# Wo stage of a two-layer graph network: rows and x loaded in four groups instead of 25 tiles

**Trace summary.** How to read it: one execution, slowest core, us unless ns; L and a number is a source line. 1 busy time by engine, 2 the same in 40 slices (tenths; PEclk the granted TensorE clock), 3 DMA queues, 4 the chain that set the end, 5 groups by cost and what they waited for, 6 DMA issues and landing times.

```text
span 2083.5 us, 24030 instructions
## 1 busy us (share of the span) xinstructions
PE 1647.6 (79%) x5635; PEld 953.1 (46%) x5635; DVE 1426.9 (68%) x2720; ACT 949.2 (46%) x3673; POOL 1148.4 (55%) x1322
## 2 busy tenths in 40 slices
PE   0388873078989888898988984777599999999998
PEld 0133331056666666666666663333244444444443
DVE  9899997788888898888988881444433444433441
ACT  6111110349999999999999993222000000000000
POOL 2000000278788887878878750000677777777772
PEclk9999996589999999999999996899799999999999
DMA  3212212264656556565565621333677777777773
GB/s 126 55 62 73 64 61 81 80 187 137 191 161 189 166 164 189 159 192 165 167 179 163 194 90 39 112 118 109 199 212 220 213 219 210 211 216 216 219 204 103
DMA packets 129602, 318.42 MB, mean 153 GB/s; under 512 B 38126, under 2 KB 38376, under 8 KB 129446
## 3 DMA queue, kind: packets, MB, share of 16 engines
q0 software_dynamic: 70240, 229.93, 38.2%
q1 hardware_dynamic: 59206, 86.80, 13.5%
HBM read 280.81 MB, written 35.86 MB: 152 GB/s over the span
## 4 chain that ended last, share of the span: by engine, by line
PE 33%; DVE 29%; DMA 20%; issue 13%; SPq 2%; DVEq 1%; ACT 0%; another core or an unknown queue 0%; POOL 0%; PEld 0%; POOLq 0%; ACTq 0%
PE sums L710 10%; PE wide L738 8%; PE wide L666 7%; DMA nodes<-x 7%; DMA node<-h2tab 6%; PE sums L801 6%; DMA out<-node 5%; DVE arena L940 4%; DVE arena L939 4%; DVE nodes L1228 2%; DVE nodes L1174 1%; DVE node L1117 1%; DVE nodes L1219 1%; DVE q_win L1035 1%; DVE q_win L1033 1%
## 5 line engine op out<-in xcount | busy, mean ns | idle before, releaser
L534 ACT ACTIVATE nodes<-arena,nodes 128x64 f32<-128x64 f32 x2840 | 682.7, 332 | 0.3 <-PE sums L710 0.3
L449 POOL DMA_INDIRECT arena<-ktab,idx x425 | 426.2, 1003 | 179.7 <-issue 113.1
L449 POOL DMA_INDIRECT arena<-h2tab,idx x425 | 448.2, 1054 | 137.5 <-issue 133.5
L666 PE MATMUL wide<-w_sb,node 128*125 128x512 f32 x1000 | 476.2, 626 | 39.6 <-DVEq L1051 36.1
L710 PE MATMUL sums<-nodes,oh 128*125 128x260 f32 x1768 | 462.1, 404 | 43.1 <-DVE nodes L1174 43.1
L710 PEld LDWEIGHTS sums<-nodes,oh 128*125 128x125 f32 x1768 | 338.5, 196 | 118.4 <-DVE nodes L1174 54.7
L801 PE MATMUL sums<-arena,oh 128*125 128x512 f32 x850 | 374.6, 599 | 8.5 <-DMA arena<-h2tab,idx 8.5
L738 PE MATMUL wide<-q_win,node 125*128 125x512 bf16 x1275 | 311.6, 382 | 8.3 <-issue 8.3
L666 PEld LDWEIGHTS wide<-w_sb,node 128*125 128x125 f32 x1000 | 192.9, 199 | 269.4 <-issue 257.1
L614 ACT ACTIVATE node<-wide 128x500 f32<-128x500 f32 x51 | 29.1, 586 | 582.5 <-PE wide L787 582.3
L1219 DVE TENSOR_TENSOR nodes<-wide,arena 128x1024 f32<-128x1024 f32 (+1 forms) x225 | 258.6, 1158 | 12.7 <-PE wide L738 12.0
(11 more groups left out here) (185 smaller groups left out, 1235.1 us busy)
## 6 DMA issues: line engine op xcount, KB each, us to landing
node<-node_tab SPq DMA_DIRECT2D x27, 531.2 KB
q_win<-qtab SPq DMA_DIRECT2D x26, 375.0 KB
qtab<-q_win SPq DMA_DIRECT2D x25, 375.0 KB
arena<-ktab,idx POOLq DMA_INDIRECT x425, 5.8
arena<-h2tab,idx POOLq DMA_INDIRECT x425, 4.6
node<-h2tab SPq DMA_DIRECT2D x26, 250.0 KB
nodes<-x SPq DMA_DIRECT2D x1, 6250.0 KB
ktab<-node SPq DMA_DIRECT2D x25, 250.0 KB
```

What stands on the lines that cost most here:

```text
L449: gp.indirect_dma_start(rows[:, b, t, :], None, tab, bass.IndirectOffsetOnAxis(ap=idx[:, b, t:t + 1], axis=0)).then_inc(s["rows_in"][b][PA ...
L534: last = act.activation(msgs[:, t, h // HH, h % HH * DH:(h % HH + 1) * DH], rows[:, 1 - b, t, h * DH:(h + 1) * DH], ACT.Copy, scale=den_in ...
L666: last = pe.matmul(out, ncol[:, b, c, :], w_sb[:, w, c, :], start=start and c == 0, stop=stop and c == KC - 1)
```

**Starting point.**

| what | before |
|---|---|
| median of three runs | 2084.33 us |
| profiled execution, its span | 2085.38 us, 2083.5 us |
| last matmul of the attention sums ends | 1270.3 us |
| store of the last window issued | 1274.03 us |
| chunk table's store, issued | 1280.14 us |
| first load of a tile's x issued | 1287.79 us |
| VectorE's first tile of the Wo stage | 1304.98 us |
| VectorE's last tile of the Wo stage | 1457.24 us |
| store of h, issue to landing | 3.5 us (median of 25) |
| last stage's first gather | 1469.16 us |
| TensorE, VectorE, ScalarE, GpSimd busy | 79%, 68%, 46%, 55% of the span |

**Task.**

```python
# N = 3125 nodes, 512 features, 50000 edges (src, dst)
h = relu(layernorm(x))
q, k = h @ Wq + bq, h @ Wk + bk                    # eight heads
scores = sum(q[src] * k[dst])                      # per edge and head
attn = softmax of scores over the edges of one src
att = segment_sum(attn * k[dst], src)              # attention stage
x = x + att @ Wo + bo                              # the Wo stage
h = relu(layernorm(x))
agg = segment_sum(h[src], dst) / max(deg, 1)       # last stage
out = x + h @ W1.T + b1 + agg @ W2.T + b2
```

**Patch.** Rows and x come in four groups of 2, 6, 8 and 9 tiles. Each group is loaded by two DMAs for the rows and two for x, of 112 and 13 partitions. The rows go to the arena, which the attention stage has finished with, in a place of their own for every tile, so no load waits for TensorE. The chunk table's store and the last stage's two first chunk loads are issued before the last two windows' stores, rows of groups 0 and 1 around the first of these, x of group 0 behind the issue of the second. TensorE and VectorE wait for a group at its first tile. TensorE waits for ScalarE's copy of alpha at the end of the attention stage.

```diff
+        attn_rows = arena[0:WIN, 0:NW * D].rearrange("p (t d) -> p t d", t=NW)
...
-        load3 = [sem("load3_0"), sem("load3_1")]
+        GROUPS = [(0, 2), (2, 6), (8, 8), (16, 9)]
+        ROW_PARTS = [(0, 112), (112, WIN)]
...
-            def store_window(n, made, stored):
+            def store_window(n, made, stored, meanwhile=lambda: None):
 
                 row = sp.value_load(chunk_i[0:1, 0, 1, bass.ds(n, 1)], min_val=0, max_val=N - WIN)
                 hold(sp, "sp", at["out_ready"], made)
                 sp.dma_start(attn_tab[bass.ds(row, WIN), :], win_out[:, :]).then_inc(at["store"], 16)
+                meanwhile()
                 hold(sp, "sp", at["store"], stored * 16)
                 sp.sem_inc(at["out_free"], 1)
...
+            def load_attn(n):
+                t0, k = GROUPS[n]
+                tab = attn_tab[t0 * WIN:(t0 + k) * WIN, :].rearrange("(t p) d -> p t d", p=WIN)
+                for p0, p1 in ROW_PARTS:
+                    sp.dma_start(attn_rows[p0:p1, t0:t0 + k, :], tab[p0:p1, :, :]).then_inc(attn_in[n], 16)
+
+            def load_x(n):
+                t0, k = GROUPS[n]
+                tab = io["x"][t0 * WIN:(t0 + k) * WIN, :].rearrange("(t p) d -> p t d", p=WIN)
+                for p0, p1 in ROW_PARTS:
+                    sp.dma_start(x_sb[p0:p1, t0:t0 + k, :], tab[p0:p1, :, :]).then_inc(x_again[n], 16)
+
             def attend_last(g, b, i):
                 sp.wait_ge(at["pk_in"][1 - b], (i + b) * 80 + 80)
-                for n in range(LAG):
-                    store_window(g + n, g + n + 1, g + n + 1)
+                store_table(1)
+                sp.wait_ge(stored_keys[1], 16)
+                hold(sp, "sp", at["pk_free"], g + 3)
+                for n in range(2):
+                    load_chunk(1, ag, n, n)
+                sp.wait_ge(tail_ready, TT // 4)
+                sp.wait_ge(act_tail_ready, CT - TT)
+                store_window(g, g + 1, g + 1, lambda: load_attn(0))
+                load_attn(1)
+                store_window(g + 1, g + 2, g + 2, lambda: load_x(0))
...
             sp.dma_start(bias[0][:, :], io["bo"].partition_broadcast(WIN)).then_inc(bias_in, 16)
-
-            store_table(1)
-            sp.wait_ge(stored_keys[1], 16)
+            for n in range(1, len(GROUPS)):
+                if n >= 2:
+                    load_attn(n)
+                load_x(n)
+
             count1 = chunk_count(sp, 1)
-            for b in range(2):
-                load_chunk(1, ag, b, b)
-
-            def load_attn(t, b, i):
-                hold(sp, "sp", s3["row_free"], t + 1)
-                sp.dma_start(nrow[:, b, :], attn_tab[bass.ds(t * WIN, WIN), :]).then_inc(load3[b], 16)
-                sp.dma_start(x_sb[:, bass.ds(t, 1), :].rearrange("p a d -> p (a d)"), io["x"][bass.ds(t * WIN, WIN), :]).then_inc(load3[b], 16)
-
-            pairs(sp, NW, load_attn)
...
                 pe.wait_ge(q_in[b], i * 16 + 16)
+                hold(pe, "pe", alpha_ready, g + 2)
...
             def wo_cols(t, b, i):
-                pe.wait_ge(load3[b], i * 32 + 32)
-                to_cols(t, b, s3)
+                for n, (t0, k) in enumerate(GROUPS):
+                    if t == t0:
+                        pe.wait_ge(attn_in[n], 16 * len(ROW_PARTS))
+                to_cols(t, b, s3, attn_rows[:, t, :])
...
+                for n, (t0, k) in enumerate(GROUPS):
+                    if t == t0:
+                        dve.wait_ge(x_again[n], 16 * len(ROW_PARTS))
                 dve.tensor_tensor(xt, xt, win_out[:, :], ALU.add).then_inc(s3["step"], 1)
```

More of the change, by code:

```diff
@@ L185, in node_sems @@
             return {n: sem(f"{p}_{n}") for n in ("turn_ready", "turn_free", "col_ready", "sum_ready", "sum_free", "out_ready", "out_free", "step", *more)}
-        s1, s3, s5 = node_sems("qk", "row_ready", "q_step"), node_sems("wo", "row_free", "q_step"), node_sems("fin", "row_free")
+        s1, s3, s5 = node_sems("qk", "row_ready", "q_step"), node_sems("wo", "q_step"), node_sems("fin", "row_free")
         store1 = [sem("store1_0"), sem("store1_1")]
-        load3 = [sem("load3_0"), sem("load3_1")]
+        GROUPS = [(0, 2), (2, 6), (8, 8), (16, 9)]
+        ROW_PARTS = [(0, 112), (112, WIN)]
+        assert GROUPS[2][0] <= NW - 2 and GROUPS[-1][0] + GROUPS[-1][1] == NW
+        attn_in = [sem(f"attn_in{n}") for n in range(len(GROUPS))]
+        x_again = [sem(f"x_again{n}") for n in range(len(GROUPS))]
         store4 = [sem("store4_0"), sem("store4_1")]
@@ L206, in chunk_sems @@
             s["rows_free"] = [sem(f"{p}_rows_free{n}") for n in range(len(PARTS))]
-            for n in ("store", "kept", "last_step"):
-                s[n] = sem(f"{p}_{n}")
+            last = "store" if p == "at" else "kept"
+            s[last] = sem(f"{p}_{last}")
             return s
@@ L625, in _ @@
         def _(pe):
-            for s in (s3, s5):
-                pe.sem_inc(s["row_free"], 2)
+            pe.sem_inc(s5["row_free"], 2)
             for s in (s1, s3, s5):
@@ L655, in turn_keys, with to_cols @@
                     last.then_inc(keys_turned[j], 1)
-            def to_cols(t, b, s):
+            def to_cols(t, b, s, src):
                 pe.wait_ge(s["turn_free"], t + 1)
                 for c in range(KC):
-                    last = pe.transpose(turn[b][:, c * WIN:(c + 1) * WIN], nrow[:, b, c * 128:(c + 1) * 128], ident[0:WIN, 0:WIN])
+                    last = pe.transpose(turn[b][:, c * WIN:(c + 1) * WIN], src[:, c * 128:(c + 1) * 128], ident[0:WIN, 0:WIN])
                 last.then_inc(s["turn_ready"], 1)
@@ L673, in qk_cols @@
                 pe.wait_ge(s1["row_ready"], t + 1)
-                to_cols(t, b, s1)
+                to_cols(t, b, s1, nrow[:, b, :])
             def qk(t, b, i):
@@ L769, in wo_cols @@
             def wo_cols(t, b, i):
-                pe.wait_ge(load3[b], i * 32 + 32)
-                to_cols(t, b, s3)
+                for n, (t0, k) in enumerate(GROUPS):
+                    if t == t0:
+                        pe.wait_ge(attn_in[n], 16 * len(ROW_PARTS))
+                to_cols(t, b, s3, attn_rows[:, t, :])
             def wo(t, b, i):
                 pe.wait_ge(s3["col_ready"], t + 1)
-                pe.sem_inc(s3["row_free"], 1)
                 pe.wait_ge(s3["sum_free"], t + 1)
                 product(wide[b][0:WIN, 0:D], b, 0).then_inc(s3["sum_ready"], 1)
-            ahead(pe, NW, 1, wo_cols, wo)
+            wo_cols(0, 0, 0)
+            for t in range(NW):
+                if t + 1 < NW:
+                    wo_cols(t + 1, (t + 1) % 2, (t + 1) // 2)
+                wo(t, t % 2, t // 2)
             count1 = chunk_count_after(pe, 1)
```

**Estimate beforehand.** The prediction took the projection stage as bound by chained loads, 6.4 us a tile, then by TensorE at 4.0 us. The last tile starting 78 us earlier, less 5 us, gave 2084 - 73 = 2011 us, range 1997 to 2032 us.

**Outcome.** New time over old: 0.969, so faster.

The kernel after takes 2019.25 us (median of 8 runs, 2014.24 to 2025.07), against 2084.28 us of the kernel before on the same chips (8 runs, 2079.35 to 2090.41). The ratio is 0.969, 95% interval 0.9672 to 0.9709: 65 us less. The profiled execution has a span of 2017.3 us.

What follows compares the result with a forecast made beforehand.

Steps and rivals of the forecast that it cites:

- Faster, in the Wo stage: Projection stage of 25 tiles: its last tile starts 78 us earlier, less 5 us; chance of faster 0.97.
- The way to the other side: Projection stage: large loads slow h's stores to over 9 us, tiles take over 6.4 us, 2085 to 2095 us; slower 0.02.
- Why the stage was slow: Projection stage: each tile's loads wait for an earlier tile's buffer, an unbroken chain of about 6.4 us a tile.
- the row with a third of the engines: Profile row: one load of x over 125 partitions at 128 GB/s, cited to show supply is quick enough.
- supply of 61 us: Projection stage: 12.8 MB of rows and x load in about 61 us, far below TensorE's 100 us.
- early start: Start of projection stage: loads no longer wait for the last store, VectorE's first tile at 1283 us, was 1305 us.
- The pace: Projection stage: TensorE sets some 4.0 us a tile, so VectorE's last tile starts 24 x 4.0 us after its first.
- 5 us for slow stores and a low clock: Projection stage: 5 us taken off the gain for h2's stores sharing engines with large loads and a low clock at first.

**Why the prediction was right, and where it was off.**

**Faster, in the Wo stage: right.** It was forecast at 2011 us (range 1997 to 2032) and came to 2019.25 us, against 2084.28 us. The way to the other side that the prediction thought strongest, stores of h so slow that the stage loses everything, had the right mechanism and too low a threshold. It put the break-even at landings of over 9 us. In the kernel after, stores that landed in 8.2 us made pairs of tiles 10.7 us apart, 2.5 us more than the landing, so 6.4 us a tile would need some 10.3 us (an estimate from these rows), and for all 25 tiles. The stores took 8 to 9 us only while the large loads were in flight, up to about 1334 us, and the median of all 25 was 2.7 us.

**Why the stage was slow: half right, and this is the main cause.** The prediction read the 6.4 us a tile as a chain in which every load waits for an earlier tile, and counted the removal of that chain as the gain. The chain was there. What made its links long was that a load over 125 partitions used 5 of the 16 DMA engines: the busy share beside such loads was 0.31 to 0.33, at 115 to 128 GB/s, where 5/16 is 0.31. With the chain kept and each load only cut into 112 and 13 partitions, the kernel took 2033.05 instead of 2085.35 us, 52 us less, where the whole change brought 65. The same cut at 115 took 2088.92 against 2085.87 us, no gain. The prediction had the row with a third of the engines in hand, and used it only to show that supply would suffice. Its supply of 61 us for the 12.8 MB goes by the 211 GB/s of a load over 128 partitions. Over 125 partitions, at 127 GB/s, it is 101 us, no less than the 100 us that TensorE was given for the 25 tiles. It gave no reason why the new loads would have the faster rate. They have it because of the cut at 112, which the prediction never mentions: with the groups kept and the cut left out the kernel took 2043.44 us, outside the range. That the forecast stayed inside it here is in part luck.

The Trainium skill, page "DMA: Bandwidth & Descriptors", section "Why a DMA increments its semaphore by 16 and not by 1", gives the rule, which holds for DMAs issued by SyncE: the engines used are the largest number up to 16 that divides the slowest dimension of both sides. That makes 5 of 125 and of 115, and 16 of 112. Both cuts and the busy shares agree with it. For some direct copies issued by GpSimd the section names an exception on trn2 that spreads them over all 16. The store of h agrees, as the kernel after shows for one store with no load beside it, 0.91 of the engines busy:

```profile
1366.50:1367.00 0.50, 0.50 (x3) 0.24 (x2) 0.33 (x2) 0.04 (x1) 0.00 (x0) 1.00 0.91 213
```

**Groups and the arena: worth less than thought, once the loads are fast.** With split loads, the kernel with groups and a late start took 2031.72 us, the kernel with one tile's loads in flight 2033.05 us, too close to tell apart. In the first of these VectorE waited 14.3 us for stores of h to land, in the second not at all, so what the groups gained in supply may have been lost to the stores; no run separates the two there. On five engines free issue matters more: groups and early start without the split took 2043.44 us, 42 us less than before. The shares are therefore not a plain sum. In the order split, groups, early start they are 52, about 1 and 12.5 us.

**The early start: right in kind, its size mis-sized.** VectorE's first tile was put at 1283 us and came at 1288.54. Two things made these 5.5 us. TensorE's first product, begun at 1279.34 us at half the clock (granted clock 0.52 from 1279.3 to 1282.5 us), was done only at about 1284.5 us. VectorE then waited 4 us more for the load of the bias bo. That load was issued at 1282.82 us, after the last window's store had landed, and took 5.70 us. The prediction did not ask what else the first tile needs. In its own sum the late first tile is most of the 8 us by which the gain was overrated. But that does not say that loading bo sooner would give them back. With four h buffers VectorE waited just as long for bo, and TensorE lost 1.0 us by it. In the kernel after, the first stores of h hang on it as well, and what it cost there no run shows. Undoing the early start cost 12.5 us.

**The pace: the sum held, its parts did not.** The forecast was 24 x 4.0 = 96 us plus 5 us for slow stores and a low clock, 101 us in all, and 1390.66 - 1288.54 = 102.1 us were measured. With four h buffers instead of two the same 24 steps took 1375.75 - 1286.05 = 89.7 us, and the kernel 2008.09 us, 11 us less than the kernel after: the same full engines, stores landing in up to 8.8 us, but no wait on them. So the wait for the landings cost 102.1 - 89.7 = 12.4 us and not 5, and the steps without it were 3.74 us on average and not 4.0. Two errors cancelled, which is luck. The Trainium skill, same page, section "Queues, rings and completion order", says that an engine takes turns between its queues packet by packet. This agrees with a store that lands in 2.7 us alone and in 8.1 us (median of eight) beside large loads.

**What stays open.** Whether the loads of one tile at a time, split, would reach 2008 us with four h buffers and the early start was not run, so what groups are worth once the stores no longer hold the pace is not known. The effect of bo's load was read from the traces, not tried by itself.

**What to carry to other kernels.**

Look at the DMA busy share of a stretch before calling its loads latency-bound: here a flat 0.31 to 0.33 with an engine waiting on loads meant that 5 of 16 engines did the work, and cutting 125 partitions into 112 and 13 was worth 52 us, for an edit of a few lines. When loads are made larger and faster, ask at once which small transfers share their engines (a store that frees a buffer, a bias for the first tile), because a store that landed in 2.7 us alone took over 8 us beside them and set the next pace. Moving an engine's first tile is not the same as moving the stage: with four h buffers VectorE waited 9 us for the bias and caught up, and TensorE lost 1.0 us. A control that keeps the number and, within 3 partitions, the size of the DMAs and changes only the divisor tells this cause from its look-alikes.

**What the hardware showed beyond expectation.**

More than three times the engines did not give three times the rate. In the kernel before, x's first load over 125 partitions moved 128 GB/s at a busy share of 0.33, which is some 24 GB/s for each engine's worth of busy share (an estimate, the rate divided by 16 times the share). Loads over 128 partitions moved 211 GB/s at 1.02, some 13 GB/s each. In the kernel after, the large loads beside the stores moved 243 GB/s at 1.06, some 14 GB/s each. With four h buffers it was 272 GB/s at 1.04. What limits the engines there, no run shows.
